# First routing of a macaron block: a power of two moved between one-hots, and the first chunk's order of work

**Profiler page.** One profiled execution on the slowest core, in us unless ns is written; L12 is line 12 of the kernel. 1 busy time (PEld: TensorE's weight loads), 2 busy tenths in 40 slices (PEclk: granted clock), 3 DMA queues, 4 the chain that ended last, 5 costly groups with the idle time before them and its releaser, 6 DMA issues. The chain is left out here.

```text
span 1576.8 us, 28773 instructions
## 1 busy us (share of the span) xinstructions
PE 1424.7 (90%) x9501; PEld 1296.3 (82%) x9502; DVE 1059.8 (67%) x2734; ACT 710.3 (45%) x1445; POOL 826.4 (52%) x842
## 2 busy tenths in 40 slices
PE   5785999999999982999999999986499999999996
PEld 4684799898989982888998999986389898989995
DVE  4886666667667744768778787846375676776763
ACT  4751434434344432355555655642144444454443
POOL 2665634334344306242666766645445665776665
PEclk9655899999999995999999999998599999999998
DMA  5531647556665554243444544422556766777854
GB/s 183 174 109 45 215 124 243 189 159 195 221 205 184 180 186 145 91 137 111 147 152 152 162 140 159 140 88 87 176 106 118 167 120 122 166 149 158 168 93 54
DMA packets 186176, 233.32 MB, mean 148 GB/s; under 512 B 15328, under 2 KB 164320, under 8 KB 186080
## 3 DMA queue, kind: packets, MB, share of 16 engines
q1 hardware_dynamic: 143072, 154.44, 30.8%
q0 software_dynamic: 43008, 77.63, 22.7%
HBM read 121.00 MB, written 111.02 MB: 147 GB/s over the span
## 5 line engine op out<-in xcount | busy, mean ns | idle before, releaser
L1065 POOL DMA_INDIRECT out<-m_yo,m_xg x160 | 269.3, 1683 | 178.1 <-ACT m_yo L1261 101.9
L1199 PE MATMUL psum<-m_w2h,m_hh 128*128 128x256 f32 x1092 | 310.6, 284 | 0.0
L1199 PE MATMUL psum<-m_w2l,m_hh 128*128 128x256 f32 x1092 | 308.9, 283 | 0.0
L1199 PE MATMUL psum<-m_w2h,m_hl 128*128 128x256 f32 x1092 | 308.9, 283 | 0.0
L1055 POOL DMA_INDIRECT m_xg<-rows,m_gidx x160 | 164.3, 1027 | 223.3 <-ACT m_yo L1256 179.9
L1248 ACT ACTIVATE m_h<-psum 128x512 f32<-128x512 f32 x320 | 189.8, 602 | 196.4 <-PE psum L1171 195.9
L1281 DVE TENSOR_TENSOR m_xl<-psum,m_xh 128x512 fp32r<-128x512 f32 x160 | 104.7, 687 | 198.0 <-ACT m_xh L1237 197.4
L1295 DVE TENSOR_TENSOR m_hl<-m_h,m_hh 128x512 fp32r<-128x512 f32 x320 | 221.9, 693 | 11.0
L1199 PEld LDWEIGHTS psum<-m_w2l,m_hh 128*128 128x128 f32 x1092 | 209.3, 192 | 1.7
L1199 PEld LDWEIGHTS psum<-m_w2h,m_hh 128*128 128x128 f32 x1092 | 209.2, 192 | 1.7
L1199 PEld LDWEIGHTS psum<-m_w2h,m_hl 128*128 128x128 f32 x1092 | 209.3, 192 | 0.0
(11 more groups left out here) (248 smaller groups left out, 3103.1 us busy)
## 6 DMA issues: line engine op xcount, KB each, us to landing
rows<-m_empty SPq DMA_DIRECT2D x16, 1440.0 KB, 9.1
m_xg<-rows SPq DMA_DIRECT2D x80, 288.0 KB, 3.3
y<-m_yo SPq DMA_DIRECT2D x80, 256.0 KB, 2.8
raw<-w SPq DMA_DIRECT2D x32, 512.0 KB, 5.6
m_raw<-w SPq DMA_DIRECT2D x32, 512.0 KB, 5.5
r_xc<-x SPq DMA_DIRECT2D x16, 512.0 KB, 6.9
rows<-r_xn SPq DMA_DIRECT2D x8, 1024.0 KB, 5.3
xa<-x SPq DMA_DIRECT2D x16, 512.0 KB, 5.2
```

The source lines that it names most:

```text
L1065: pool.indirect_dma_start(stream[:, :], bass.IndirectOffsetOnAxis(xg[j % NXG][:, t, TOKEN:TOKEN + 1].bitcast(U32), axis=0), yo[b][:, t, :] ...
L1199: last = pe.matmul(out, a[p][:, f, at + t * P:at + (t + 1) * P], b[w][:, f, :], start=(n == 0), stop=(n == 3 * FC - 1))
```

**Old kernel.**

| | us |
|---|---|
| median of 3 runs | 1575.7 (1575.13 to 1575.96) |
| profiled execution, its own time | 1578.58 |
| its span in the profile | 1576.8 |
| TensorE matmuls busy | 1424.7 (90%) |
| VectorE busy | 1059.8 (67%) |
| GpSimd busy | 826.4 (52%) |
| ScalarE busy | 710.3 (45%) |

**Task.**

```python
logits = xf @ gate_w.T                       # 8192 x 16 experts
probs = sigmoid(logits)
top_vals, sel = top_k(probs, 2)
weights = top_vals / (top_vals.sum(-1) + 1e-6)
flat_sel = sel.reshape(-1)
onehot = one_hot(flat_sel, 16)
ranks = take_along_axis(cumsum(onehot, 0), flat_sel[:, None], 1)[:, 0] - 1
valid = ranks < 1280                         # capacity
slot = where(valid, flat_sel * 1280 + ranks, sentinel)
padded = zeros.at[slot].set(x_rep)           # 16 experts x 1280 rows
h = gelu(einsum('ecd,edf->ecf', padded, w1)) # 256 -> 512
out_padded = einsum('ecf,efd->ecd', h, w2)   # 512 -> 256
out = (gathered * valid * weights).sum over the 2 picks
x = x + 0.5 * ffn(layernorm(x)); x = x + attn(layernorm(x)); x = x + 0.5 * ffn(layernorm(x))
```

**Change tried.** The power of two of the chunk goes from the row one-hots (128 wide, on VectorE and GpSimd) to the token code in the tile one-hots (160 wide, on VectorE). It is scaled by 2 to the minus 6, and the base that is subtracted in the end is moved by as much. The row one-hots keep one operation of two. For the first chunk, VectorE and GpSimd work out statistics and norm factors of four tiles and then of the other four, each as its half of the input lands. ScalarE takes the exponentials of the first chunk before the norm of the second, where they came after it.

```diff
-CODE_BASE = SEQ * (127 + 10)
+CODE_LOW = 6
+CODE_BASE = SEQ * (127 + 10 - CODE_LOW)
...
-            dve.tensor_scalar(s.token_code[:], token_i[:], float(SEQ - 1), None, ALU.add)
+            for c in range(CHUNKS):
+                dve.tensor_scalar(s.token_code[:, c, :], token_i[:], float(SEQ - 1), float(2.0 ** (c - CODE_LOW)),
+                                  ALU.add, ALU.mult)
...
+    def dve_first_stats(self, dve):
+
+        for h in range(2):
+            tiles = range(h * HALF, (h + 1) * HALF)
+            stat, meanvar = ((self.first_half, self.first_half), (self.stat, self.meanvar))[h]
+            dve.wait_ge(self.x_in[0][h], 16)
+            for j in tiles:
+                last = dve.bn_stats(self.stats[:, j, :], self.xc[0][:, j, :])
+            last.then_inc(stat, 1)
+            dve.wait_ge(stat, 1)
+            stand_alone(dve, self.s)
+            for j in tiles:
+                last = dve.bn_aggr(self.mv[:, j, :], self.stats[:, j, :])
+            last.then_inc(meanvar, 1)
+
+    def pool_first_scale(self, pool):
+
+        for h in range(2):
+            pool.wait_ge((self.first_half, self.meanvar)[h], (self.FIRST_MEANVAR, 1)[h])
+            norm_factors(pool, self.s, self.mv, self.vareps, self.rstd, self.shift, (self.first_half, self.scaled)[h],
+                         (self.FIRST_MEANVAR, 0)[h], slice(h * HALF, (h + 1) * HALF))
...
     def act_norm(self, act, c, tiles=range(TPC)):
-        if 0 in tiles:
+        if self.picks and c == 0:
+            if 0 in tiles:
+                act.wait_ge(self.first_half, self.FIRST_MEANVAR + NORM_STEPS)
+            else:
+                act.wait_ge(self.scaled, NORM_STEPS)
+        elif 0 in tiles:
...
             dve.tensor_scalar(self.onehot_row[:, j, 0, :], s.iota_tile[:, 0:P], self.lowf[:, 0, j:j + 1],
-                              float(2 ** c), ALU.is_equal, ALU.mult)
+                              None, ALU.is_equal)
             for k in range(TOPK):
                 dve.tensor_scalar(self.onehot_tile[:, j, k, :], s.iota_tile[:], self.tilef[:, k, j:j + 1],
-                                  s.token_code[:, j:j + 1], ALU.is_equal, ALU.mult).then_inc(self.onehots, 1)
+                                  s.token_code[:, c, j:j + 1], ALU.is_equal, ALU.mult).then_inc(self.onehots, 1)
...
             pool.tensor_scalar(self.onehot_row[:, j, 1, :], self.s.iota_tile[:, 0:P], self.lowf[:, 1, j:j + 1],
-                               float(2 ** c), ALU.is_equal, ALU.mult).then_inc(self.row_onehots, 1)
+                               None, ALU.is_equal).then_inc(self.row_onehots, 1)
...
-                for c in range(WHOLE):
-                    r.pool_scale(pool, c)
+                r.pool_first_scale(pool)
+                r.pool_scale(pool, 1)
                 chunks(step)
...
                 r.act_norm_turn(act, 0)
+                r.act_exp(act, 0)
                 r.act_norm(act, 1)
-                r.act_exp(act, 0)
                 chunks(step)
...
-                r.dve_stats(dve, 0)
+                r.dve_first_stats(dve)
                 r.dve_stats(dve, 1)
                 chunks(step)
```

More of the change, by code:

```diff
@@ L126, in setup_constants @@
     s.spare = sb("spare", [P, TPE], F32)
-    s.token_code = sb("token_code", [P, TPC], F32)
+    s.token_code = sb("token_code", [P, CHUNKS, TPC], F32)
     s.gw = sb("gw", [P, DC, E], F32)
@@ L225 @@
     CHOSEN = 7
+    FIRST_MEANVAR = 2
     n = TPC
@@ L283, in __init__ @@
             self.row_onehots = sem("row_onehots")
+            self.first_half = sem("first_half")
             self.listed = sem("listed")
@@ L287, in __init__ @@
         self.counted = sem("counted")
-        self.read = [sem(f"read{u}") for u in range(7)]
+        self.read = [sem(f"read{u}") for u in range(6)]
     def small_buffers(self, sb):
```

**Estimate beforehand.** The start was taken as bound by a statistics-to-norm chain, the middle chunks by ScalarE, the last two by VectorE's one-hots. Gains of 0.9 + 0.5 + 1.5 = 2.9 us gave 1572.8 us, range 1569.8 to 1576.0.

**After the run.** The kernel needs nearly the same time, 0.31% less.

| | before | after |
|---|---|---|
| median, us (21 runs each) | 1576.28 (1572.66 to 1579.81) | 1570.49 (1567.05 to 1577.19) |
| span of the profiled execution, us | 1576.8 | 1567.1 |

The ratio is 0.9969, 95% interval 0.9959 to 0.9979: the kernel is faster by 4.9 us (1576.28 x 0.0031), between 3.3 and 6.5 us; the two medians as they stand are 5.8 us apart. The times of the shortened kernels further down spread by 1.4 to 4.0% with no second state to be told from the first, so their medians take in every run. The two profiled executions are 9.7 us apart, which is more than the kernels are; they are read here for where time goes, and not for how much.

What follows compares the result with a forecast made beforehand.

Steps and rivals of the forecast that it cites:

- the start: First chunks of the first routing: statistics by halves and earlier exponentials bring VectorE's choice forward; 0.9 us counted.
- the middle chunks: Middle chunks of the first routing: cheaper row one-hots fall mostly in slack, as ScalarE sets the period; 0.5 us.
- the end: Last two chunks of the first routing: VectorE's one-hots decide, less disturbed by GpSimd, and a wait goes; 1.5 us.
- a TensorE that is 90% busy: After the routing: TensorE is 90% busy, so the whole 2.9 us is carried to the end.
- The wait of the last list matmul: End of the first routing: the 0.31 us wait for GpSimd's row one-hot would be gone.
- GpSimd's single operation: GpSimd's row one-hots: about 0.461 us each, as a 128x128 tensor_tensor, instead of 0.786; eight save 2.6 us a chunk.
- VectorE's own row one-hots: VectorE's row one-hots in the first routing: taken as unchanged, with no gain counted.
- The clock as the way to the other side: TensorE's clock drops earlier or returns later in shifted work: about 4 us more, 1577 us; slower had 7%.

Runs made afterwards that it cites:

- the shortened kernels: Kernels with only the constants and the first routing, both expert phases and the attention left out: 148.35 us before the change, 141.81 after.

**Why the prediction was right, and which of its terms were off.**

The main cause of the measured 4.9 us (ratio 0.9969, 0.9959 to 0.9979) is GpSimd's row one-hot with one operation instead of two. The first routing goes over the tokens in chunks of 1024. TensorE adds each chunk's slots to a list by matmuls of two one-hots, half of which wait for GpSimd's row one-hots, and it has the next chunk's transposes behind them in its program; the logits follow these, and the exponentials on ScalarE follow the logits. With GpSimd's one-hots alone changed (VectorE's still multiplied), the first routing run by itself took 143.24 us where it took 148.35 unchanged and 141.81 with the whole change. In the whole kernel, with the row one-hots of both engines changed and the old start kept, 3.8 us were gained (1.6 to 5.8). The new start is the smaller part: with only the one-hots changed the routing took 144.22 us, so it adds 144.22 - 141.81 = 2.4 us.

- **The predicted time.** 1572.8 us had been forecast against 1575.7, a gain of 2.9 us; 4.9 was measured, in the same direction and inside the range. But 51% had been given to a change within 0.2%, and it was 0.31%. The sum of 0.9 for the start, 0.5 for the middle chunks and 1.5 for the end was too low in its first two terms. By the routing run by itself the three come to 2.4, 2.4 and 1.7 us, 6.5 in all. That all of a gain reaches the end had been argued from a TensorE that is 90% busy, a share of the whole span; 4.9 of 6.5 us were measured there, and the interval, 3.3 to 6.5, leaves open whether any of it is lost.
- **The end of the routing: 1.5 us, about right.** From the start of the seventh chunk's ranking to that of the last list matmul the kernels with one operation need 1.7 us less or a little more (12.97 + 9.47 us before; 12.31 + 8.47 with the one-hots alone changed). In the last chunk VectorE steps from one tile to the next in 0.63 us where it took 0.75. The wait of the last list matmul, which the prediction let go to nothing, went from 0.31 to 0.16 us. That VectorE is less disturbed when GpSimd does less is what the prediction counted on, and the run with GpSimd's operation alone away shows it: tile one-hots of 319 and 314 ns instead of 344. The Trainium skill, GPSIMD Engine Reference, Specifications, states that GpSimd's interfaces to SBUF are shared with VectorE, with contention for those of VectorE's instructions that run in a two-port mode or have two inputs in SBUF. These numbers agree with a contention; whether these instructions ran in such a mode no run here shows.
- **The middle: 0.5 us, the step that failed in size.** The prediction took the middle chunks for ScalarE's, from one chunk in which its copies of the transposed input had no wait. That holds for a chunk whose predecessor had its logits at half clock. With two operations it doesn't hold after a chunk with logits at full clock: there the exponentials and the norm come 1.5 us sooner, the list still waits for GpSimd, and ScalarE waited 0.50 and 0.20 us for transposes behind it. The next chunk's first logits then start 7.05 to 7.25 us after the exponentials, in five places of three profiles, and 6.43 us after them everywhere in the middle with one operation: 0.6 to 0.8 us each time. The routing by itself gained 148.35 - 144.22 = 4.1 us from the one-hots, of which the end is 1.7, so the middle is 2.4 us by difference. Not all of it is that wait. In each of the five profiles with one operation, and in none of the three with two, one or two chunks had their first logits at full clock as well: eight of them took 1.08 us instead of 1.94, and the ranking followed 7.34 to 7.51 us after the exponentials instead of 8.16. How the 2.4 us divide between the two, and what holds the clock up, stays open.
- **The start: 0.9 us predicted, about 2.4 us by difference in the routing alone.** Its first steps came as forecast: first norm at 12.14 us instead of 14.02, exponentials at 23.77 where 24.0 was expected, and the second norm 1.0 us sooner. The first ranking came 1.5 us sooner (31.93 for 33.39), where 0.9 had been counted. In the whole kernel the start alone gave 1.6 us with an interval from nothing to 3.5, so that 0.9 isn't excluded there. Against the routing with GpSimd's operation alone away (143.24 us) it would be 1.4 us, so whether it brings more than the 1.5 us seen at the first ranking isn't shown.
- **GpSimd's single operation: 0.46 us expected, 0.65 measured.** The row it was taken from is another operation. Start to start it is 5.0 us for eight, so 0.63; the Trainium skill, Perfetto Trace Analysis, GPSIMD Engine Instruction, advises to time GpSimd by such spacings and not by the reported duration, and here the two differ by 0.02 us. Eight of them save 0.6 to 2.1 us in a chunk (5.64 to 7.10 before) and never the 2.6 that had been counted, which was enough.
- **VectorE's own row one-hots: taken as unchanged.** They lost an operation and went from 254 to 284 ns in the profiled pair. The saved operation on VectorE is no cause of the gain: with it put back the routing took 143.24 us, and without it 144.22, in ranges that overlap.
- **The clock as the way to the other side.** The forecast feared 4 us from a clock that falls earlier. Logits at half clock cost 1.5 us a chunk in both kernels, and how many chunks have them changes from one execution to the next (five of the last six chunks had them in the profile before, three in the profile after, four with the one-hots alone changed). It widens the spread of the times; no shift of it against the change was seen. That the kernels with one operation have the last logits of a chunk at full clock more often isn't shown by three and five profiles; for a chunk's first logits the profiles part, in favour of the change, as said above.

**What to carry to other kernels.**

When an engine works in a fixed order, the last of its inputs to come holds back all that stands behind it, so look for the slowest helper of such a block and not for the busiest engine: GpSimd was busy for 55% of the routing when that ran by itself unchanged, against 75% for VectorE, and still set when TensorE could go on. Put a scalar factor on that operand of a product whose instruction already has a second operation and whose engine isn't the one waited for. And read a periodic stage in more than one period: a resource with slack in one period can be the limit in the next, when something else there runs faster.

**What was unexpected in the hardware.**

Taking work from GpSimd shortened VectorE's instructions: 344 to about 318 ns for a 128x160 f16 tensor_scalar, of the same form, two operations before and after, and GpSimd's eight one-hots took anything from 5.64 to 7.10 us before but 4.92 to 5.18 after.

A single-operation 128x128 f16 tensor_scalar on VectorE was not faster than one with two: 284 ns in the changed kernel, 254 in the kernel before. Beside the same quicker GpSimd it took 283 ns with two operations and 266 to 284 with one.

The granted clock that the profile lists for the first 40 us can't be taken as it stands. It reads 1.00 in the kernel before at both of these rows of the timeline:

```profile
22.10 3.51 PE L468 MATMUL psum<-gw,r_xnT 128*128 128x64 f32 x16
...
37.27 2.00 PE L468 MATMUL psum<-gw,r_xnT 128*128 128x64 f32 x16
```

The same 16 matmuls took 3.51 and then 2.00 us, as they do later: 3.51 us from 82.83 on, at 0.50, and 2.00 from 68.11 on, at 0.95. The durations of a recurring group tell the clock better there. The Trainium skill, TensorE: Matmul & The Clock Gate, Seeing it yourself, warns that the clock events of a trace have been seen to be unreliable, and these two rows agree.
